# A graph layer on one core: the engines' block opened without GpSimd's drain at its end

**Profiler page.** The page is one execution under the profiler, slowest core; times in us unless marked ns, Lnnn a source line. Parts: engine busy times, 40 slices in busy tenths (PEclk is TensorE's granted clock), DMA queues, the critical chain, the costliest instruction groups (busy, mean ns, idle before and its releaser), DMA issues.

```text
span 1259.9 us, 18711 instructions
## 1 busy us (share of the span) xinstructions
PE 753.8 (60%) x3665; PEld 510.2 (40%) x3665; DVE 1030.9 (82%) x3336; ACT 867.4 (69%) x2192; POOL 948.3 (75%) x989
## 2 busy tenths in 40 slices
PE   3775000011132223333149999999999999999990
PEld 1442000000011112222126676766676766767670
DVE  6998999999999999999966766666666667666672
ACT  4797888878878887888876555565555665555653
POOL 6777777777777777777777777777777777777775
PEclk9998555565566666666669999999999999999996
DMA  8577999999999999999942333433344444444321
GB/s 292 174 278 244 344 416 414 404 391 377 396 387 369 390 360 357 359 367 345 355 156 86 106 109 115 118 116 121 116 121 119 123 121 123 119 121 120 115 94 69
DMA packets 88977, 293.15 MB, mean 233 GB/s; under 512 B 29946, under 2 KB 45600, under 8 KB 64030
## 3 DMA queue, kind: packets, MB, share of 16 engines
q1 hardware_dynamic: 33806, 117.34, 26.3%
q10 hardware_dynamic: 14368, 102.81, 19.8%
q0 software_dynamic: 40688, 71.81, 19.0%
HBM read 168.28 MB, written 128.82 MB: 236 GB/s over the span
## 4 chain that ended last, share of the span: by engine, by line
PE 42%; DVE 41%; DMA 5%; ACT 5%; issue 3%; POOL 2%; ACTq 0%; SPq 0%; POOLq 0%; DVEq 0%
PE ps L1005 23%; DVE xy L761 15%; DVE bst L818 15%; PE ps L977 7%; PE ps L966 7%; DMA out_dram<-xd,six 3%; ACT xy L532 3%; PE ps L990 3%; DVE oh_lo L739 2%; PE ps L999 2%; POOL out_dram L481 2%; PE ps L957 1%; DVE var L808 1%; DVE oh_hi L737 1%; DMA out_dram<-xy 1%
## 5 line engine op out<-in xcount | busy, mean ns | idle before, releaser
L470 POOL DMA_INDIRECT look<-degree_root_table,tix x394 | 372.5, 945 | 120.0 <-issue 119.4
L532 ACT ACTIVATE xy<-xy,nmr,rstd 128x256 f32<-128x256 f32 (+1 forms) x783 | 404.2, 587 | 35.0 <-DVE nmr L782 25.3
L1005 PE MATMUL ps<-w_sb,ab 128*128 128x256 f32 x1584 | 386.8, 399 | 0.0
L966 PE MATMUL ps<-xs,match 128*1 128x256 f32 x394 | 123.4, 396 | 424.4 <-ACT xs L591 270.9
L1005 PEld LDWEIGHTS ps<-w_sb,ab 128*128 128x128 f32 x1584 | 306.1, 198 | 65.6 <-issue 24.6
L818 DVE BATCH_NORM_STATS2 bst<-xy 128x6 f32<-128x256 f32 (+1 forms) x783 | 282.8, 402 | 0.0
L481 POOL DMA_INDIRECT out_dram<-xd,six x197 | 197.7, 1003 | 60.1 <-issue 53.4
L451 POOL DMA_INDIRECT xs<-in_x_dram,rix x191 | 188.2, 985 | 59.4 <-issue 56.1
L761 DVE TENSOR_TENSOR xy<-xy,ps 128x2048 f32<-128x2048 f32 x98 | 222.5, 2271 | 0.3 <-DMA xy<-in_x_dram 0.3
L462 POOL DMA_INDIRECT xd<-in_x_dram,rix x182 | 173.7, 955 | 55.5 <-issue 55.5
L966 PEld LDWEIGHTS ps<-xs,match 128*1 128x1 f32 x394 | 17.3, 80 | 476.4 <-issue 476.2
(11 more groups left out here) (84 smaller groups left out, 911.3 us busy)
## 6 DMA issues: line engine op xcount, KB each, us to landing
xy<-in_x_dram SPq DMA_DIRECT2D x97, 1024.0 KB, 8.8
out_dram<-xy ACTq DMA_DIRECT2D x97, 1024.0 KB, 8.4
kr<-edge_keys SPq DMA_DIRECT2D x99, 128.0 KB
xs<-in_x_dram SPq DMA_DIRECT2D x762, 1.0 KB
look<-degree_root_table,tix POOLq DMA_INDIRECT x394, 6.3
out_dram<-xd,six POOLq DMA_INDIRECT x197, 2.5
xs<-in_x_dram,rix POOLq DMA_INDIRECT x191, 3.0
xd<-in_x_dram,rix POOLq DMA_INDIRECT x182, 3.6
```

What stands on the lines that cost most here:

```text
L470: nc.gpsimd.indirect_dma_start(look[:, t, k:k + 1], None, table, bass.IndirectOffsetOnAxis(ap=tix[:, t, k:k + 1], axis=0)).then_inc(s_look ...
L532: ins = nc.scalar.activation(xy[0:pc, slot, r, :], xy[0:pc, slot, r, :], ACT.Identity, scale=rstd[0:pc, slot, r:r + 1], bias=nmr[0:pc, slo ...
L966: nc.tensor.matmul(ps_c, match[:, t // 2 % NM, t % 2, 0:1], xs[:, t % KX, :], start=True, stop=True).then_inc(s_csum, 1)
L1005: last = nc.tensor.matmul(acc, ab[:, q % NA, m, h, k, :], w_sb[:, m, k, :], start=False, stop=(h == 1 and m == 1 and k == KB - 1))
```

**Old kernel.**

- time, median of 3 runs: 1261.62 us (1261.3 to 1262.21)
- profiled execution: its own time: 1261.68 us
- profiled execution: span: 1259.9 us
- DVE busy: 1030.9 us (82%)
- POOL busy: 948.3 us (75%)
- ACT busy: 867.4 us (69%)
- PE busy: 753.8 us (60%)
- POOL: indirect scatters to the output: 197, mean 1003 ns busy

**Reference program.**

```python
def reference(x, src, dst, W1, W2, b):
    n = x.shape[0]
    out_deg = max(segment_sum(1, src), 1.0)
    in_cnt = segment_sum(1, dst)
    t1 = x @ W1
    msg = t1[src] + x[src] * x[dst] @ W2
    msg = msg / (sqrt(out_deg[src]) * sqrt(out_deg[dst]))[:, None]
    embed = where(in_cnt > 0, t1 + segment_sum(msg, dst), 0) + b
    embed = leaky_relu(embed, 0.01)
    embed = embed / max(norm(embed, axis=1), 1e-12)
    return layernorm(x + embed)
```

**Patch.** The block is opened with an option by which GpSimd executes no drain of its own when the block closes; the other four engines keep theirs, and the rendezvous by semaphores stays. Nothing else is edited. Each transfer of the kernel increments a semaphore that some engine waits for before the block closes.

```diff
@@ -285,7 +285,7 @@
         s_done = sem("s_done")
         s_scat = sems("s_scat", 4)
 
-        block = ctx.enter_context(nc.Block())
+        block = ctx.enter_context(nc.Block(no_gpsimd_drain=True))
 
         def parts(c):
             return (PL, RL) if c == CHUNKS else (P, R)
```

**Forecast.** The prediction took GpSimd to set the kernel's end, with its closing drain wholly on the path. It summed 1261.62 - 8.07 = 1253.55 us, rendezvous perhaps 0.1 us more or less, and forecast 1253.6 us, range 1252.8 to 1255.5.

**Outcome.** Faster: a run takes 0.7% less time than it did.

| | before | changed |
|---|---|---|
| time, median | 1261.46 us (4 runs, 1261.28 to 1262.21) | 1252.56 us (4 runs, 1251.76 to 1253.27) |
| profiled execution: its own time, span | 1261.68, 1259.9 us | 1252.98, 1251.2 us |
| end of the last scatter's issue to the end of the span | 10.0 us | 1.9 us |

The ratio is 0.993, with a 95% interval of 0.9916 to 0.9944: faster, by 8.9 us between the medians. (1249.90 us, 1248.92 + 0.98, to 1259.9 us gives the 10.0; 1249.30 to 1251.2 us the 1.9.)

The account below looks back on a forecast made before the run.

Parts of the forecast that it names:

- The claim that the end is GpSimd's: Kernel's end: GpSimd, not the engines with high busy shares, sets it; ScalarE finishes at 1242.8 us, the last scatter issues at 1248.92 us.
- The term for the drain: Block's close: GpSimd's drain of 8071 ns lies wholly on the path with nothing under it; removing it saves 8.07 us.
- The strongest rival: After the block: descriptor queue housekeeping still delays the measured end, time stays 1261.6 us; chance of within 0.2% was 0.07.
- The starting level and the range: Whole kernel: sum starts from 1261.62 us before the change; forecast 1253.6 us, range 1252.8 to 1255.5 us.
- 0.1 us for the rendezvous: Block's close: the rendezvous kept after the change may take perhaps 0.1 us more or less, estimated from rows of 17 to 51 ns.

Follow-up runs that it names:

- run 15: Not a run's label but a count: the kernel before, unaltered, measured 15 times more beside the follow-up kernels; median 1260.66 us, 1259.56 to 1262.33.

**Why the prediction was right in its mechanism and missed its range.**

**What decides the time.** The change made the kernel faster because GpSimd's drain at the close of the block stood alone at the end: 8.07 us in the trace of before, started 0.2 us after GpSimd had left its program, with every transfer landed and every other engine waiting. Without it, the stretch from GpSimd's last branch to the end of the span went from 8.5 us (1251.4 to 1259.9) to 0.4 us (1250.8 to 1251.2). With that one instruction put back alone the kernel took 1260.81 us, against 1260.66 us for the kernel before and 1252.44 us for the changed kernel on the same chip. That is shown, and it is the main cause.

**The claim that the end is GpSimd's.** Right, and understated. The prediction read it from the last 20 us. GpSimd's waits show that it holds for the whole kernel: 979 indirect transfers, each about 1 us busy and 0.3 us until the next, from 4 us to 1249 us, with only two longer waits. VectorE has the higher busy share (82% against 75%), but GpSimd's 948 us busy (75%) and its gaps, 301 us, fill the time up to the last scatter's issue.

**The term for the drain, 8.07 us.** Right. The closings of the two kernels differ by 8.1 us; the drain put back was 8.068 us long.

**The strongest rival: the queue's housekeeping has to be done anyway, and the time stays at 1261.6 us.** Wrong for the measured time: the execution was 1.8 us longer than its span both before (1261.68 and 1259.9) and after (1252.98 and 1251.2), so nothing behind the block took it over. Its picture of the drain as housekeeping fits, though: with six drains placed where all transfers had landed, a drain took 0.046 us with no transfers since the last one, 1.28 us after 15, 7.6 us after 93, and 8.0 to 8.3 us after 413 and 458.

**The starting level and the range: the step that failed.** The term that was mis-sized is the level of the kernel before. The sum started from 1261.62 us, the median of three runs that lay within 0.9 us, allowed 0.1 us for the rendezvous, and put the lower bound 0.75 us below the sum, as if that level were exact and as if every execution reached the closing at the same moment. The changed kernel's median was 1252.56 us, 0.24 us below the range's end at 1252.8. In 15 further runs the kernel before took 1259.56 to 1262.33 us, median 1260.66 us, 0.96 us under the level used. From there the prediction's own sum, 1260.66 - 8.07 = 1252.59 us, lands where both sets of the changed kernel lie (1252.56 and 1252.44 us). That it lands within 0.1 us is partly luck: by means it is 1260.87 - 8.07 = 1252.80 us against 1252.51 us for the nine runs of the changed kernel.

So of the measured 8.9 us, 8.1 us are the closing. Most of the other 0.8 us went when the kernel before was run 15 times more: beside these runs the difference of the medians is 8.2 us. The four runs of the kernel before in the first comparison all took 1261.28 us or more, which only four of the 15 later ones did; whether that was chance or something of those first runs isn't known. An extra effect of some tenths from the new form of the rendezvous isn't excluded by the intervals, which are over 1 us wide to each side, but no row shows one: from the last scatter's start to the end of the span the changed kernel's two traces have 2.9 us, the kernel before 11.0 us and the one with the drain put back 10.8 us.

**Where that scatter comes from.** Not from waits for the other engines: behind 25 us none kept GpSimd longer than its usual 0.3 us. Its chain has no slack, so tenths of a microsecond add up to the end: the transfer behind the wait for the edge keys began between 23.43 and 24.31 us in four traces (of the kernel before, of the changed one twice, and with the drain put back), and the 182 gathers of destination rows took 173.3 to 174.3 us in total. What makes a gather longer in one execution than in another stays open. Two traces of the same changed program began their last scatter at 1248.32 and 1247.78 us. TensorE's clock, which rose about 2 us earlier in the changed kernel's trace, looked like the reason for 0.6 us; but with the drain put back alone the clock rose late, and the last scatter still began at 1248.38 us. TensorE's clock is not what set it there.

**What a page would have suggested.** The Trainium skill, page "VectorE: DVE Perf Modes", section "The DRAIN you can't avoid", describes the drains that the runtime puts at a program's beginning and end as about 12 ns, constant, on all five engines. Whether it means the drains of a kernel's own block too, it doesn't say. In the trace of before, SyncE's closing drain (7 ns) and the opening ones (7 to 10 ns, but GpSimd's 188 ns) are as short; GpSimd's closing one, 8071 ns, TensorE's, 3747 ns, ScalarE's, 1566 ns, and VectorE's, 199 ns, are not. The measurement decides, and only GpSimd's was on the path.

**What to carry to other kernels.**

Look at the sequencer's instructions behind the last useful work: they aren't counted as busy, and an 8 us drain is invisible in busy shares, slices and timeline. Here GpSimd had issued 979 indirect transfers, each waited for by its semaphore; its closing drain still added 8.1 of 1260 us, and leaving it out gave that back whole, where merely starting it before the last landing gave 1.3 us in one run. What a closing drain costs in another kernel is read from its row in the trace. When a forecast is a subtraction of one exactly known term, the width of the range is that of the baseline, and three runs within 0.9 us don't show it: 15 runs spread over 2.8 us.

**What the runs showed of the hardware that wasn't expected.**

- A GpSimd drain's length depended on its indirect transfers since the previous drain, although all had landed: 0.046 us for none, 0.082 us each at 15 and 93 row gathers, then hardly more at 413 and 458 transfers of mixed kinds (8.29 and 8.04 us). A second drain right behind the first took 0.046 us.
- That work didn't wait for the last landing: with the drain ahead of the last waits, it ended 8.1 us after the last scatter had been issued (1248.83 us) and 6.7 us after it had landed, in the one trace of that kernel.
- In that kernel the sequencer reached the drain at 1243.4 us, four scatters ahead of the engine; the drain's duration in the trace then contains the wait for them (13.56 us shown, of which 8.1 us lie behind the last scatter's issue).
- GpSimd was idle 0.30 us between two indirect transfers, also where a wait that had been met stood between them: 394 look-ups of 0.94 us, 120.0 us idle in all.
